# Four graph layers over 64 graphs: column-banded heads, leaky ReLU on ScalarE, merged score and value matmuls, another order of work

## The chip, the cores and the metric

The kernel runs on one core of a Trainium2 chip. The time is that of the device in microseconds, for one execution of the whole program; the figure before is the median of three runs. Beside it stands one profiled execution, from which every row below comes. The core has five engines that run their own instruction streams and wait for one another by semaphores: TensorE (PE, with its weight loads as PEld), VectorE (DVE), ScalarE (ACT), GpSimd (POOL) and SyncE (SP, which here only issues DMAs).

## The reference, cut to what matters

There are 64 graphs of 128 nodes with 128 features. `x` is 64 x 128 x 128, `adj` a 0/1 matrix per graph, `nodemask` is all ones. Four layers follow one another, each as `x = layernorm(x + layer(x))`, with no weights in the norm:

```
L0: two convolutions over the nodes (1 and 17 taps) with batch norm and relu;
    A = exp(-distance of 3-dim projections) * adj;  x_nmp = A @ relu(x @ w_msg.T + b)
    a GRU gate: r, z = sigmoid(...), n = tanh(gi_n + r * gh_n), out = (1 - z) * n + z * x
L1: h = x @ W, 4 heads of 32;  e = e_i[:, None] + e_j[None, :]
    e = where(e > 0, e, 0.2 * e);  e = where(adj > 0, e, -9e15)
    out = softmax(e) @ h
L2: 8 heads of 16: softmax(q k.T / 4, masked by adj) @ v, then @ Wo + bo
L3: h = x @ W.T + b;  att = sigmoid(h @ a1 [rows] + h @ a2 [columns] + att_b) * adj * masks
    att = att / (sum(att) + 1e-8);  out = (att @ h) * mask
```

Everything is fp32. Where the kernel uses bf16 it splits a number into three bf16 pieces, or it moves masks and ones that bf16 holds exactly.

## The kernel before, in words

The graphs are taken in 16 groups of four, called quads. A tile of a quad is 128 partitions x 4 x 128, one bank of PSUM for fp32. There are eight banks with fixed uses: A, B and C for layer 0, D for layer 1, F, G and H for layer 2, I for layer 3.

The program is a software pipeline of 24 steps, all unrolled. In step t every engine goes through its own list in `ORDERS` (lines 64 to 116) by `run` (line 313): an entry `(name, behind, ...)` does the piece `name` for quad t - behind, if there is such a quad. So the four layers of different quads are interleaved, and in each engine's stream the order is exactly that of its list; a piece whose input isn't there blocks what stands behind it. The lists are cyclic: the first entries of one engine's step may belong to the same moment as the last ones of another's. TensorE's list reaches from quad t - 1 (layer 0) to t - 6 (layer 3). Semaphores count events; `nth(q, per, k)` is the value to wait for.

What the change touches, with the lines before:

- **Norms.** `norm_stats` (line 1096) does bn_stats on DVE for each graph, which gives mean and spread of even and odd elements apart. Seven small DVE instructions (lines 1106 to 1114) combine them for the quad to mean and variance plus epsilon. `root` on POOL (line 459) raises that to the power -0.5, and `norm_apply` (line 1116) on DVE subtracts and multiplies for each graph.
- **Layer 1.** `l1_transposes` puts x1 transposed into bank D, ACT copies it to x1T. `l1_scores` (line 653) multiplies with the 8 score vectors `wa`, DVE copies the result and splits e_j into three bf16 pieces. `l1_values` (line 659) multiplies with W, ACT copies it into `h1x`, which has a column of ones for each head. Then, graph by graph: `l1_logits` on TensorE brings mask plus e_j into bank D; on DVE `l1_logits` (line 1202) adds e_i (`zi`), takes the leaky ReLU (`zl`) and the negative maximum; ACT `l1_exp` (line 933); TensorE `l1_turn` transposes the four heads' weights, ACT copies them; TensorE `l1_output` (line 692) multiplies with 32 values and the ones of each head, 33 columns wide, the turned weights being the stationary side; DVE `l1_output` (line 1212) takes the reciprocal of the sums, multiplies, and adds x1 into `y1`. Bank D is the only one for all of it.
- **Layer 2.** Its output (line 758) is already made in bands: `l2_output` writes four heads at a time to partitions 0, 32, 64 and 96, with stationary sides 32 wide; `l2_output_back` turns it.
- **Layer 3.** `l3_scores` (line 793) multiplies x3T with two vectors, DVE copies, negates and splits (line 1257); `l3_values` (line 799) multiplies with W; `l3_rows` (line 807) transposes the pieces in bf16, ACT copies them, `l3_logits` (line 814) adds them over 512 columns with a matmul of ones; ACT `l3_exp` (line 1018) takes exp(-logit); DVE `l3_att` (line 1273) adds one, takes the reciprocal and multiplies with the adjacency, for two graphs at a time; `l3_output` follows per pair.

In TensorE's list the stretch around the closing of the layers is: `l0_close`, `l0_project`, `l2_close`, `l0_messages`, `l2_transposes`, `l2_project`, `l1_transposes`, `l0_distances`. DVE's list ends a step with the norms of layers 1 and 0, `l2_close`, `l2_transposes`, half of `l3_weights`, `l0_apply` and the small pieces that open the next quad.

## Time and profile before

| | us |
|---|---|
| median of 3 runs (1100.72 to 1105.18) | 1103.46 |
| profiled execution | 1105.66 |
| its span | 1103.6 |
| TensorE, a matmul in flight | 947.0 (86%) |
| TensorE, weight loads | 689.3 (62%) |
| VectorE busy | 815.4 (74%) |
| ScalarE busy | 482.0 (44%) |
| GpSimd busy | 242.5 (22%) |

The span is that of the instructions of the profiled execution; its own time is a little longer. A busy share is an average over the filling (to about 270 us), eleven full steps (to about 916) and the draining. The mean granted clock of TensorE is 0.933 of full speed. The chain of waits that ended last gives 66% of the span to TensorE, 21% to DVE, 7% to issuing, 3% to ACT and 2% each to POOL and DMA.

### The profile page before, as it was taken

How to read it: one execution, taken by the hardware profiler on the slowest of the kernel's cores; microseconds unless marked ns; L12 is line 12 of the kernel's file. 1: busy time of each engine (PE TensorE's matmuls, PEld its weight loads, DVE VectorE, ACT ScalarE, POOL GpSimd, SP SyncE). 2: the span in 40 equal slices, each digit the busy share in tenths (PEclk: the TensorE clock that was granted, in tenths of full speed). 3: DMA queues.
4: the chain of work that ended last, by engine and by line, in shares of the span. 5: the costliest groups of instructions: out<-in, count | busy, mean ns of one | idle time of the engine just before them, and what ended most of it. 6: DMA issues, size and time to landing. Idle time of an engine off the chain costs nothing.

```text
span 1103.6 us, 18720 instructions
## 1 busy us (share of the span) xinstructions
PE 947.0 (86%) x6679; PEld 689.3 (62%) x6694; DVE 815.4 (74%) x2478; ACT 482.0 (44%) x1049; POOL 242.5 (22%) x259
## 2 busy tenths in 40 slices
PE   4887979899999999899999998999999997776443
PEld 3574747586767676676767675867676664554332
DVE  3256466667879797978889888979787977765664
ACT  3133334545354545545454546453545443433120
POOL 6011212130404031312213131304040312121010
PEclk8999989999999999999999999999999998778675
DMA  5000301212120404031222222221304030123000
GB/s 132 1 20 1 86 30 50 68 50 68 41 68 12 108 19 101 26 95 33 60 67 60 68 60 68 60 68 48 71 12 105 22 80 29 48 60 88 31 10 19
DMA packets 47074, 59.11 MB, mean 54 GB/s; under 512 B 4961, under 2 KB 43062, under 8 KB 43222
## 3 DMA queue, kind: packets, MB, share of 16 engines
q1 hardware_dynamic: 46198, 57.26, 19.4%
q0 software_dynamic: 304, 0.66, 0.4%
q8 instruction: 53, 0.87, 0.3%
q14 instruction: 39, 0.32, 0.1%
q10 hardware_dynamic: 480, 0.01, 0.0%
HBM read 40.74 MB, written 17.17 MB: 52 GB/s over the span
## 4 chain that ended last, share of the span: by engine, by line
PE 66%; DVE 21%; issue 7%; ACT 3%; POOL 2%; DMA 2%; SPq 0%; POOLq 0%; DVEq 0%; ACTq 0%
PE bankB L602 5%; PE bankC L613 5%; PE bankC L616 4%; PE bankD L695 4%; DVE stats L1100 3%; PE bankD L514 3%; PE bankH L514 3%; PE bankH L767 3%; PE bankF L709 2%; PE bankG L710 2%; DVE x L1119 2%; PE bankH L712 2%; DMA qst<-turn_qk 2%; PE bankB L583 1%; PE bankA L625 1%
## 5 line engine op out<-in xcount | busy, mean ns | idle before, releaser
L462 POOL TENSOR_TENSOR rstd<-ve,half 128x4 f32<-128x4 f32 x64 | 64.7, 1011 | 675.3 <-DVE ve L1114 675.3
L938 ACT ACTIVATE p<-zl,nm 128x128 f32<-128x128 f32 x256 | 81.7, 390 | 82.8 <-DVE nm L1210 82.8
L602 PE MATMUL bankB<-h,tap2T 128*128 128x256 f32 x256 | 80.1, 401 | 0.7 <-ACT ea L892 0.7
L613 PE MATMUL bankC<-wihraw,w2T 128*128 128x256 f32 x288 | 79.9, 389 | 0.0
L695 PE MATMUL bankD<-h1x,p1T 128*128 128x33 f32 x512 | 66.9, 276 | 5.5 <-ACT p1T L945 4.1
L695 PEld LDWEIGHTS bankD<-h1x,p1T 128*128 128x128 f32 x512 | 63.1, 194 | 11.8 <-ACT p1T L945 10.5
L1204 DVE TENSOR_TENSOR zi<-bankD,e 128x512 f32<-128x512 f32 x64 | 44.0, 687 | 31.9 <-PE bankD L683 30.8
L616 PE MATMUL bankC<-wihraw,w2T 128*128 128x256 f32 x256 | 67.0, 385 | 0.0
L945 ACT ACTIVATE p1T<-bankD 128x512 f32<-128x512 f32 x64 | 38.2, 597 | 46.6 <-PE bankD L514 46.6
L1279 DVE RECIPROCAL w2raw<-w2raw 128x256 f32<-128x256 f32 x32 | 56.1, 1753 | 1.1
L1230 DVE TENSOR_REDUCE nm<-bankF 128x4 f32<-128x512 f32 x64 | 44.1, 689 | 16.9 <-PE bankF L733 16.4
L481 POOL TENSOR_TENSOR pieces<-rest,pieces 128x512 bf16<-128x512 f32 x32 | 37.4, 1189 | 82.5 <-ACT pieces L984 82.5
L996 ACT ACTIVATE p2T_even<-bankF 128x512 f32<-128x512 f32 x32 | 19.1, 598 | 78.0 <-PE bankF L755 78.0
L613 PEld LDWEIGHTS bankC<-wihraw,w2T 128*128 128x128 f32 x288 | 48.8, 189 | 4.3
L1240 DVE RECIPROCAL rc<-bankH 128x8 f32<-128x8 f32 x64 | 13.0, 203 | 48.1 <-PE bankH L514 48.1
L616 PEld LDWEIGHTS bankC<-wihraw,w2T 128*128 128x128 f32 x256 | 45.2, 189 | 4.9
L1208 DVE SCALAR_TENSOR_TENSOR zl<-zi 128x512 f32<-128x512 f32 x64 | 46.2, 722 | 2.2
L1230 DVE TENSOR_REDUCE nm<-bankG 128x4 f32<-128x512 f32 x64 | 43.9, 685 | 4.1 <-PE bankG L733 4.0
L1210 DVE TENSOR_REDUCE nm<-zl 128x4 f32<-128x512 f32 x64 | 43.9, 686 | 2.2
L827 PE MATMUL bankI<-h3x,w2raw 128*128 128x129 f32 x128 | 24.9, 325 | 23.3 <-DVE y L1299 16.2
L476 POOL TENSOR_TENSOR rest<-qf,pieces 128x512 f32<-128x512 f32 x32 | 42.6, 1353 | 7.7 <-ACT pieces L979 7.7
L514 PE MATMUL bankD<-ident,p 128*128 128x128 f32 x256 | 39.9, 280 | 4.2 <-ACT p L938 4.1
(292 smaller groups left out, 2489.3 us busy)
## 6 DMA issues: line engine op xcount, KB each, us to landing
turn_qk<-pieces SPq DMA_DIRECT2D x32, 384.0 KB, 3.0
kst<-turn_qk SPq DMA_DIRECT2D x32, 384.0 KB
qst<-turn_qk SPq DMA_DIRECT2D x32, 384.0 KB
x<-in_x SPq DMA_DIRECT2D x16, 256.0 KB, 3.9
adj<-in_adj SPq DMA_DIRECT2D x16, 256.0 KB, 4.2
out<-res SPq DMA_DIRECT2D x16, 256.0 KB, 2.3
kst<-turn_qk SPq DMA_DIRECT2D x16, 128.0 KB
qst<-turn_qk SPq DMA_DIRECT2D x16, 128.0 KB
```

The source lines that it names most:

```text
L462: g_.tensor_tensor(rstd[i][:, :], ve[i][:, :], half[:, :], ALU.pow).then_inc(rstd_r[i], 1)
L514: return nc.tensor.transpose(o, i, ident[0:size, 0:size])
L602: last = mm(both, weights, h1[:, 1, :, j:j + HALF], start=j == 0, stop=j == PAIRS)
L613: last = mm(even, w2T[:, 2 * k, :], hd[:, 0, :, k:k + HALF], start=k == 0, stop=k == PAIRS)
L616: last = mm(odd, w2T[:, 2 * j + 1, :], hd[:, 1, :, j:j + HALF], start=j == 0, stop=j == PAIRS - 1)
L695: last = mm(bD[:, h, 0:D1 + 1], p1T[:, h, :], h1x[:, g, h, :], start=True, stop=True)
L938: last = a_(p1[:, h, :], zl[:, h, :], ACT.Exp, bias=nm1[:, h:h + 1])
L1204: v.tensor_tensor(zi[:, :, :], bD[:, :, :], e1[:, g, 0:H1].unsqueeze(2).to_broadcast([128, H1, 128]), ALU.add).then_inc(S["zi_r"], 1)
L1208: v.scalar_tensor_tensor(zl[:, :, :], zi[:, :, :], SLOPE, zi[:, :, :], ALU.mult, ALU.max).then_inc(S["zl_r"], 1)
L1210: v.tensor_reduce(nm1[:, :], zl[:, :, :], AX.X, ALU.max, negate=True).then_inc(S["nm1_r"], 1)
L1230: v.tensor_reduce(nm2[:, 4 * i:4 * i + 4, g], (bF, bG)[i][:, :, :], AX.X, ALU.max, negate=True).then_inc(S["nm2_r"], 1)
L1279: v.reciprocal(t3[:, at, :], t3[:, at, :]).then_inc(S["d3_r"], 1)
```

## The change

Nothing is computed differently in exact arithmetic, except that the sigmoid is built from other functions and the norm's statistics from another instruction.

- `l1_output` now has the 32 values of a head as stationary side and the turned weights (128 columns) as moving side, and writes each head to its band of 32 partitions of bank D. ACT copies the band tile for each graph to `o1s`; after the fourth graph TensorE turns all four back (`l1_output_back`), and DVE divides and adds x1 for the quad at once. The sums come from the exp's accumulated output (`accum_out`), not from a column of ones.
- Leaky ReLU with the addition of e_i is four ACT instructions of the function Prelu per graph, reading PSUM; DVE only takes the maximum.
- Scores and values of layers 1 and 3 are one matmul each, 136 and 130 columns wide, two graphs at a time in one bank, and ACT (layer 1) or DVE (layer 3) empties the bank between the pairs.
- The rows of layer 3 are an fp32 transpose of the score column broadcast to 128 columns; DVE adds column score and constant; ACT computes tanh, relu(-z), |tanh| and exp(-relu(-z)); DVE forms (|tanh| + 1) * exp * 0.5 * adjacency in two instructions for all four graphs.
- The norms use bn_aggr on DVE per graph; POOL adds epsilon, then takes the power.
- The order lists of all engines are new.

The diff, cut to its core (SP's list, semaphore names, constants and preparation left out in part):

```diff
     "PE": [
+        ("l1_logits", 3, 2), ("l2_output", 5, 0), ("l2_weights", 5, 2, 0), ("l2_weights", 5, 2, 1),
+        ("l0_conv", 2, 12), ("l0_conv", 2, 13), ("l0_conv", 2, 14), ("l2_output_back", 5, 0), ("l0_conv", 2, 15),
+        ("l0_conv", 2, 16), ("l2_output_turn", 5, 0), ("l2_weights", 5, 3, 0), ("l1_turn", 3, 2), ("l2_output", 5, 1),
+        ("l2_weights", 5, 3, 1), ("l0_gate_hn", 2), ("l1_output", 3, 2), ("l2_output_back", 5, 1), ("l0_gate_r", 2),
+        ("l3_transposes", 6), ("l1_logits", 3, 3), ("l2_output_turn", 5, 1), ("l0_gate_z", 2), ("l2_output", 5, 2),
+        ("l0_gate_n", 2), ("l3_values", 6, 0), ("l2_output_back", 5, 2), ("l2_output_turn", 5, 2),
+        ("l0_transposes", 1), ("l1_turn", 3, 3), ("l2_output", 5, 3), ("l3_values", 6, 1), ("l1_output", 3, 3),
+        ("l2_output_back", 5, 3), ("l0_close", 2), ("l1_output_back", 3), ("l0_project", 1), ("l3_rows", 6),
+        ("l2_output_turn", 5, 3), ("l2_close", 5), ("l1_transposes", 2), ("l0_messages", 1), ("l1_values", 2, 0),
+        ("l1_values", 2, 1), ("l2_transposes", 3), ("l0_distances", 1), ("l2_project", 3), ("l2_maximum", 4, 0),
...
     "DVE": [
+        ("l1_scores", 2), ("l0_messages", 1), ("l2_project", 3), ("l3_weights", 6), ("l2_norm", 5),
...
+        ("l2_output", 4, 0), ("l0_mix", 1), ("l0_gate_r", 1), ("l3_close", 6), ("l3_transposes", 5),
+        ("l2_output", 4, 1), ("l0_gate_z", 1), ("l1_logits", 2, 3), ("l0_u", 1), ("l2_output", 4, 2),
+        ("l3_values", 5, 0), ("l0_update", 1), ("l0_transposes", 0), ("l3_values", 5, 1), ("l2_output", 4, 3),
+        ("l0_close", 1), ("l1_output_back", 2), ("l0_apply", 1), ("l1_norm", 2), ("l3_logits", 5), ("l2_close", 4),
+        ("l2_transposes", 2), ("l0_project", 0),
     ],
     "Activation": [
+        ("l0_update", 2), ("l2_output_turn", 5, 2), ("l2_weights", 5, 3, 1), ("l1_turn", 3, 3),
+        ("l2_output_back", 5, 3), ("l0_transposes", 1), ("l1_output", 3, 3), ("l0_project", 1), ("l0_s", 1),
+        ("l2_output_turn", 5, 3), ("l1_transposes", 2), ("l1_values", 2, 0), ("l2_fetch", 4), ("l1_values", 2, 1),
+        ("l2_transposes", 3), ("l3_logits", 6), ("l2_project", 3), ("l0_distances", 1), ("l1_rows", 2),
...
+        ("l2_weights", 4, 1, 1), ("l1_leaky", 2, 2), ("l2_weights", 4, 2, 0), ("l2_output_back", 4, 0),
+        ("l1_exp", 2, 2), ("l2_output_turn", 4, 0), ("l2_weights", 4, 2, 1), ("l0_nmp", 1), ("l1_turn", 2, 2),
...
@@ POOL @@
             def root(i, q):
+                gp.wait_ge(mv_r[i], nth(q, 1, 1))
+                g_.tensor_scalar(ve[i][:, :], mv[i][:, :, 1], EPS, None, ALU.add).then_inc(ve_r[i], 1)
                 gp.wait_ge(ve_r[i], nth(q, 1, 1))
                 g_.tensor_tensor(rstd[i][:, :], ve[i][:, :], half[:, :], ALU.pow).then_inc(rstd_r[i], 1)
@@ TensorE @@
-            def l1_scores(q):
...
-            def l1_values(q):
+            def l1_values(q, r):
+                if r == 0:
+                    pe.wait_ge(S["x1T_r"], nth(q, 1, 1))
+                else:
+                    pe.wait_ge(S["h1x_r"], nth(q, 2, 1))
+                for g in range(2):
+                    last = mm(he1[:, g, :], x1T[:, 2 * r + g, :], w1e[:, :], start=True, stop=True)
                 last.then_inc(S["h1n_ps"], 1)
...
-                    last = mm(bD[:, h, 0:D1 + 1], p1T[:, h, :], h1x[:, g, h, :], start=True, stop=True)
+                    last = mm(bD[D1 * h:D1 * h + D1, 0, :], h1x[:, g, h, :], p1T[:, h, :], start=True, stop=True)
                 last.then_inc(S["u1_ps"], 1)
+
+            def l1_output_back(q):
+                pe.wait_ge(S["u1s_r"], nth(q, QUAD, QUAD))
+                transposes(bD, o1s).then_inc(S["u1n_ps"], 1)
...
+            def l3_values(q, r):
...
+                    last = mm(he3[:, g, :], x3T[:, 2 * r + g, :], w3e[:, :], start=True, stop=True)
...
+            def l3_rows(q):
...
+                    last = transpose(bI[:, g, :], e3[:, g, 0:1].to_broadcast([128, 128]))
@@ ACT @@
+            def l1_leaky(q, g):
+                act.wait_ge(S["z1_ps"], nth(q, QUAD, g + 1))
...
+                for h in range(H1):
+                    last = a_(zl[:, h, :], bD[:, h, :], ACT.Prelu, bias=e1[:, g, h:h + 1], alpha=SLOPE)
+                last.then_inc(S["zl_r"], 1)
...
-                    last = a_(p1[:, h, :], zl[:, h, :], ACT.Exp, bias=nm1[:, h:h + 1])
+                    last = a_(p1[:, h, :], zl[:, h, :], ACT.Exp, bias=nm1[:, h:h + 1], accum_out=den1[:, g, h:h + 1])
...
+            def l1_output(q, g):
+                act.wait_ge(S["u1_ps"], nth(q, QUAD, g + 1))
...
+                a_(o1s[:, g, :], bD[:, 0, :], ACT.Copy).then_inc(S["u1s_r"], 1)
...
+            def l3_logits(q):
+                act.wait_ge(S["l3_r"], nth(q, 1, 1))
...
+                a_(th3[:, :, :], t3[:, :, :], ACT.Tanh, scale=0.5).then_inc(S["th_r"], 1)
+                act.wait_ge(S["th_r"], nth(q, 1, 1))
+                a_(t3[:, :, :], t3[:, :, :], ACT.Relu, scale=-1.0).then_inc(S["mn_r"], 1)
+                a_(th3[:, :, :], th3[:, :, :], ACT.Abs).then_inc(S["ab_r"], 1)
+                act.wait_ge(S["mn_r"], nth(q, 1, 1))
+                a_(t3[:, :, :], t3[:, :, :], ACT.Exp, scale=-1.0).then_inc(S["t3_r"], 1)
@@ DVE @@
+                for g in graphs:
+                    last = v.bn_aggr(mv[i][:, g, :], stats[i][:, g, :])
+                last.then_inc(mv_r[i], 1)
...
-                v.tensor_tensor(zi[:, :, :], bD[:, :, :], e1[:, g, 0:H1].unsqueeze(2).to_broadcast([128, H1, 128]), ALU.add).then_inc(S["zi_r"], 1)
-                v.scalar_tensor_tensor(zl[:, :, :], zi[:, :, :], SLOPE, zi[:, :, :], ALU.mult, ALU.max).then_inc(S["zl_r"], 1)
                 v.tensor_reduce(nm1[:, :], zl[:, :, :], AX.X, ALU.max, negate=True).then_inc(S["nm1_r"], 1)
...
+            def l1_output_back(q):
+                dve.wait_ge(S["p1_r"], nth(q, QUAD, QUAD))
+                v.reciprocal(rc1[:, :, :], den1[:, :, :]).then_inc(S["rc1_r"], 1)
+                dve.wait_ge(S["u1n_ps"], nth(q, 1, 1))
...
+                v.tensor_tensor(y1[:, :, :], o1[:, :, :], x1[:, :, :], ALU.add).then_inc(S["y1_r"], 1)
...
+            def l3_att(q):
...
+                v.scalar_tensor_tensor(th3[:, :, :], th3[:, :, :], 1.0, t3[:, :, :], ALU.add, ALU.mult).then_inc(S["sg_r"], 1)
+                v.scalar_tensor_tensor(att3[:, :, :], th3[:, :, :], 0.5, adjT[:, place(q):place(q, QUAD), :], ALU.mult, ALU.mult).then_inc(S["att3_r"], 1)
...
+            def l0_apply(q):
+                if later(q):
+                    dve.wait_ge(S["y1_r"], nth(q, 1, 0))
+                norm_apply(0, q, x1, bC, S["x1_r"])
```

## Rows read from the trace of the kernel before

**Rows 1.** The page: span, then each engine's busy us (share), instructions.

```profile
span 1103.6 us, 18720 instructions
PE 947.0 (86%) x6679; PEld 689.3 (62%) x6694; DVE 815.4 (74%) x2478; ACT 482.0 (44%) x1049; POOL 242.5 (22%) x259
```

**Rows 2.** Stretches: length, busy PE, PEld, DVE, ACT, POOL; clock, DMA share, GB/s.

```profile
386.40:444.80 58.40, 55.48 (x417) 40.88 (x417) 49.96 (x154) 29.56 (x66) 14.21 (x14) 1.00 0.23 61
503.30:563.30 60.00, 57.05 (x417) 42.05 (x418) 50.00 (x155) 29.60 (x66) 14.21 (x14) 0.97 0.22 59
...
391.00:396.00 5.00, 3.36 (x21) 2.31 (x20) 4.83 (x17) 3.29 (x6) 2.68 (x4) 1.00 0.07 29
...
513.00:518.00 5.00, 5.00 (x27) 3.97 (x25) 3.77 (x9) 0.77 (x2) 1.00 (x2) 0.67 0.00 0
```

**Rows 3.** Timeline of PE, 386 to 395: start us, duration, instruction, [idle before, releaser].

```profile
387.95 0.60 PE L514 MATMUL bankC<-ident,yT 128*128 128x128 f32 x4 [0.69 <-ACT s1T L1015]
...
393.66 0.66 PE L514 MATMUL bankH<-ident,x 128*128 128x128 f32 x4 [0.96 <-DVE x L1119]
395.00 1.13 PE L709 MATMUL bankF<-x2T,wq 128*128 128x512 f32 x2 [0.69 <-ACT x2T L950]
```

**Rows 4.** Groups of PE instructions by shape: count, busy us, mean ns, idle before.

```profile
L695 PE MATMUL bankD<-h1x,p1T 128*128 128x33 f32 x512 | 66.9, 276 | 5.5 <-ACT p1T L945 4.1
...
L796 PE MATMUL bankI<-w3a,x3T 128*128 128x2 f32 x128 | 17.6, 260 | 0.7 <-ACT x3T L1011 0.7
```

**Rows 5.** Timeline of PE, 421.8 to 424.7 us.

```profile
421.83 0.60 PE L514 MATMUL bankD<-ident,p 128*128 128x128 f32 x4
422.26 0.38 PE L753 MATMUL bankG<-ident,mask 128*128 128x512 bf16 x1
422.48 0.39 PE L755 MATMUL bankG<-qst,kst 115*128 115x128 bf16 x4
422.80 0.65 PE L767 MATMUL bankH<-p2T_even,v2x 128*32 128x128 f32 x16
423.37 0.39 PE L753 MATMUL bankF<-ident,mask 128*128 128x512 bf16 x1
423.60 0.39 PE L755 MATMUL bankF<-qst,kst 115*128 115x128 bf16 x4
423.82 1.03 PE L695 MATMUL bankD<-h1x,p1T 128*128 128x33 f32 x8
424.69 0.38 PE L753 MATMUL bankG<-ident,mask 128*128 128x512 bf16 x1
```

**Rows 6.** Groups of DVE instructions by shape.

```profile
L1279 DVE RECIPROCAL w2raw<-w2raw 128x256 f32<-128x256 f32 x32 | 56.1, 1753 | 1.1
L1208 DVE SCALAR_TENSOR_TENSOR zl<-zi 128x512 f32<-128x512 f32 x64 | 46.2, 722 | 2.2
...
L1204 DVE TENSOR_TENSOR zi<-bankD,e 128x512 f32<-128x512 f32 x64 | 44.0, 687 | 31.9 <-PE bankD L683 30.8
...
L1100 DVE BATCH_NORM_STATS2 stats<-bankC 128x6 f32<-128x128 f32 x64 | 14.2, 285 | 0.3 <-PE bankC L514 0.3
...
L1110 DVE TENSOR_SCALAR mv<-mom 128x4 f32<-128x4 f32 x64 | 10.9, 170 | 2.2
```

**Rows 7.** Timeline of DVE: layer 0's statistics and its apply in one step.

```profile
390.19 0.89 DVE L1100 BATCH_NORM_STATS2 stats<-bankC 128x6 f32<-128x128 f32 x4
...
395.97 1.36 DVE L1119 TENSOR_SCALAR x<-bankC,mv,rstd 128x128 f32<-128x128 f32 x4
```

**Rows 8.** Groups of ACT instructions by shape.

```profile
L938 ACT ACTIVATE p<-zl,nm 128x128 f32<-128x128 f32 x256 | 81.7, 390 | 82.8 <-DVE nm L1210 82.8
...
L1006 ACT ACTIVATE o2T<-bankH 128x128 f32<-128x128 f32 x64 | 17.4, 272 | 40.6 <-PE bankH L514 39.3
...
L862 ACT ACT_TABLE_LOAD x1 | 1.3, 1283 | 7.9 <-issue 7.9
```

**Rows 9.** The power of the norms on POOL.

```profile
L462 POOL TENSOR_TENSOR rstd<-ve,half 128x4 f32<-128x4 f32 x64 | 64.7, 1011 | 675.3 <-DVE ve L1114 675.3
```

More of the change, by code:

```diff
@@ L832, in _ @@
                          l0_gate_z=l0_gate_z, l0_gate_n=l0_gate_n, l0_close=l0_close, l1_transposes=l1_transposes,
-                         l1_scores=l1_scores, l1_values=l1_values, l1_rows=l1_rows, l1_logits=l1_logits, l1_turn=l1_turn,
-                         l1_output=l1_output, l2_transposes=l2_transposes, l2_project=l2_project, l2_maximum=l2_maximum,
+                         l1_values=l1_values, l1_rows=l1_rows, l1_logits=l1_logits, l1_turn=l1_turn,
+                         l1_output=l1_output, l1_output_back=l1_output_back, l2_transposes=l2_transposes, l2_project=l2_project, l2_maximum=l2_maximum,
                          l2_rows=l2_rows, l2_weights=l2_weights, l2_output=l2_output, l2_output_back=l2_output_back, l2_output_turn=l2_output_turn,
-                         l2_close=l2_close, l3_transposes=l3_transposes, l3_scores=l3_scores, l3_values=l3_values,
-                         l3_rows=l3_rows, l3_logits=l3_logits, l3_output=l3_output))
+                         l2_close=l2_close, l3_transposes=l3_transposes, l3_values=l3_values,
+                         l3_rows=l3_rows, l3_output=l3_output))
         @block.scalar
```

214 lines of the change are left out of this document (86 added, 128 removed), and 52 rows, old and new, of the table ORDERS.

## The prediction

> **What bounds the kernel now.** First the page's engine line [rows 1]: of a span of 1103.6 us TensorE has a matmul in flight for 947.0, VectorE (DVE) is busy 815.4, ScalarE (ACT) 482.0, GpSimd (POOL) 242.5. Then the table of stretches [rows 2], cut at the kernel's own beat: one step of the pipeline (four graphs in each of the layers) takes 58.4 to 58.6 us in nine of the eleven full steps (the first row is one) and 60.0 in the other two (the second row is one). In such a step TensorE is busy 55.48 us and idle 2.92; DVE 49.96, ACT 29.56. So a step is TensorE's own work plus about 3 us of waits. Third, the timeline of TensorE [rows 3] says where these lie: 0.69, 0.96 and 0.69 us, 2.34 of the 2.92, all within nine microseconds (386 to 395), and in that place DVE is busy 4.83 us of 5 [rows 2]. So each step has a knot where DVE, which over the step has time to spare, is for a while the engine that decides: it closes layer 0, 1, 2 and the sigmoid of layer 3 one after the other there. The change has to be priced in both: less work in TensorE's 55.5 us, and what becomes of the knot.
>
> **TensorE's work, per step.** [Rows 5] give the prices at the full clock, read from start to start, since durations overlap: four fp32 transposes 0.43 us (421.83 to 422.26), a 512-wide bf16 matmul or four of 128 0.22 (423.60 to 423.82), the eight instructions of l1_output of one graph 0.87 (423.82 to 424.69), and the sixteen of l2_output, which write column bands of 32, 0.57 (422.80 to 423.37), so 0.285 for eight.
> - l1_output of four graphs becomes banded: 4 x (0.87 - 0.285) = 2.34 saved. The output now is transposed and must be turned back: 4 transposes per step, 0.43. Net -1.91.
> - l1_scores and l3_scores go, 8 instructions each per step. They have a moving side of 8 and 2 columns, but [rows 4] show 260 ns for one with 2 columns against 276 for one with 33: the weights' load sets the pace, so each group costs as l1_output did, 0.87. Together -1.74.
> - The values' matmuls grow from 128 to 136 and 130 columns. By columns at most 6% of 0.87 and 2%: +0.07.
> - l3_rows turns from bf16 to fp32 (0.22 to 0.43), l3_logits' matmul of 0.22 goes: 0.
> - Sum: -3.58 us per step.
>
> Each banded group starts late: the bf16 group before it starts at 422.48 and needs 0.22, the banded one starts at 422.80, so 0.10 passed [rows 5]; behind it nothing is lost. Four more groups: +0.4, between 0 (the 0.10 may be a wait for the exponentials) and 0.8 (if it is paid on leaving as well). The Trainium skill, "TensorEngine Tiling (Array Packing)", section Key Properties, says that changing the tiling mode drains TensorE, and so speaks against bands in groups as small as these. The gap in the row is of that sign; if a drain were some 0.3 us at both ends, four groups would give back 2.4 us and the banding nothing. The row of a banded group followed at once by a bf16 one says that it isn't. So TensorE's own part is -3.2 per step.
>
> **DVE, per step.** Gone: zi and zl of four graphs, (687 + 722) ns x 4 = 5.6 us; the sigmoid's two reciprocals of 1753 ns with their companions, from about 4.9 to 1.4 for two 512-wide instructions, -3.5 [rows 6]; the small steps of the four norms, seven of about 0.16 each [rows 6], become four bn_aggr. That operation is in no row; between 0.08 (a small one's spacing) and 0.28 (that of the bn_stats beside it, on 128 columns) each; I take 0.1, four to a norm, so -0.4 per norm, and plus 0.3 per norm at the upper end. DVE falls from 50 to about 38 us. None of this counts by itself; it counts where DVE holds TensorE, in the knot.
>
> **ACT, per step.** Added: leaky ReLU of four graphs, 16 activations like the exp's (390 ns each, so 1.2 to 1.3 us per graph [rows 8]), four copies of 272 ns, two more 512-wide activations in layer 3 than the eight smaller ones weigh, about +0.6. The exp now also writes its sum. No row shows what that costs: 0 at the low end, 0.39 (another activation of the same shape) at the high one; I take 0.14, half of the shortest activation shown (272 ns), as it moves one number. ACT rises from 29.6 to about 38.5 us of 57, no bound in total. For leaky ReLU a rule speaks against the move: the Trainium skill, "ScalarE: Activation LUTs", Rules for kernel authors, wants relu and max on VectorE. By the rows four activations of 0.39 stand against 1.41 us on DVE, a draw in time; what decides here is which engine holds TensorE, and in the knot that is DVE.
>
> **The knot after.** I walk it from the close of layer 0. Before, DVE started these statistics at 390.19 and the apply at 395.97 [rows 7], 5.8 us, as the two other norms, y2 and a pair of the sigmoid came between. After: statistics 0.89, bn_aggr 0.4, then l1_output_back, placed ahead of the apply: reciprocal 0.2, two 512-wide instructions at 0.69 = 1.6, then the apply 1.36 = 4.25. Ahead of the statistics DVE has, since yT was done, the adjacency copy and mask (0.9), one half of layer 3's values (0.5), l2_output (0.45), so 6.1 from l0_close to the new l1_transposes. TensorE has in between l0_close 0.43, l1_output_back 0.43, l0_project 1.72, l3_rows 0.43, a turn 0.14 and l2_close 0.87 = 4.0. Wait: 2.1. Next, the second pair of merged values has to wait till ACT has emptied the bank: 0.4 + latencies = 0.65. x2 then comes 3.8 us behind x1 (statistics and aggregate 1.3, POOL's root, now two instructions, the 1011 ns one [rows 9] and a small one, 1.4, apply 1.1) while TensorE has 2.9 with that wait: 0.8. l0_distances waits for the two scalings of DVE behind x2: 0.4. Outside the knot the exp of graph 3 with the tanh and an exp ahead of l2_output (5,3): 0.4, and at the start of the step leaky and exp of graph 2 with an exp of layer 2 between them: 0.3. Sum 4.65, start to start. The three waits of before, in the same measure (a group's duration ends 0.17 to 0.3 after the next could start), are 3.0. So waits grow by 1.65 (estimate; from -1, if bn_aggr and the sums are nearly free, to +4).
>
> **The sum.** 58.4 - 3.2 + 1.65 = 56.85 us per step, -1.55. Eleven full steps and the halves of the filling and draining ones, sixteen steps' worth of work: -25. In the drain each layer's chain loses the reciprocal pair (2 x 2.4 us, of which one stood on the path) and the three-way split of layer 3, gains ACT's four 512-wide steps; I take -1 for each of the last five steps, -5. Own time of the profiled execution 1105.66 (2.1 beyond its span) less 30 = 1075.7; the median of the runs is 1103.46, 2.2 lower, so 1073. The DMAs are the same; only the output's write now goes out ahead of the row maxima, when its data have long been there: 0.
>
> **The rivals.**
> - *The whole of TensorE's saving arrives.* If the new order leaves waits of 3 us as before: 16 x 3.2 + 5 = 56, 1047. For it: DVE has 12 us less per step, and all waits of before hang on DVE. Against: the new l1_output_back stands as one block ahead of x1. Chance 0.26.
> - *The clock takes it back.* In 513 to 518, right behind the knot, the granted clock was 0.67 in one step (a part at 1.2 GHz, the rest at 2.4), and that step took 60.0 instead of 58.4 [rows 2]. With more idle in the knot it may fall in each step: 14 x 1.6 = 22, 1095. For it: TensorE's idle time ahead of it grows. Against: with 1.64 us idle of 5 [rows 2] it stayed at 1.00 in most steps. Chance 0.10.
> - *ACT becomes what TensorE waits for: slower.* On two graphs in a step (the third and the fourth) leaky ReLU and exp stand ahead of TensorE's l1_turn and of the emptying of layer 2's banks, with no more than 0.5 us of slack by my walk. Each 0.1 us that writing a sum costs beyond my 0.14 is 8 x 0.1 = 0.8 us per step. From 0.33 us each the gain is gone; at 0.5 each the step is 56.85 + 2.9 = 59.7, and the time 1103.5 + 21 - 5 = 1119. Chance 0.08.
> - *The functions don't share a table.* The trace loads tables three times in all, 1283 ns each [rows 8], with exp, tanh, relu and square mixed. Leaky ReLU is not among what it shows. If its table were another, 8 loads per step, 10.3 us of ACT, of which at least 5 in TensorE's way: 1073 + 80 = 1153. The Trainium skill, "ScalarE: Activation LUTs", Table sets, lists tanh, relu and abs with exp and doesn't speak of the leaky form. Chance 0.04.
>
> **How the numbers follow.** The forecast has 0.52, with its own range of 1057 to 1090. Range for 8 in 10: 1038 to 1098, down through the first rival and up through the clock's; the two slower cases and the edges are left out. A change of under 0.5% (5.5 us) can't be told from none. Faster by more: 0.52 + 0.26 and most of the clock's case, less what the forecast loses at its upper edge, 0.80; same 0.08; slower 0.12.
>
> **What would show it.** Right: the l1_output group some 0.3 us from start to start for eight instructions; 256 fewer matmul instructions in the scores' lines; TensorE's busy time per step near 52.5 us; DVE near 38, ACT near 39; the longest wait of TensorE at the transposes of x1, released by DVE. Wrong: ACT as the releaser of most of TensorE's idle time; a gap of 0.2 us or more on both sides of each banded group; table loads in the steps; the granted clock below 0.9 in the steady steps; a step under 55.5 us (then my walk overrates the knot).

## The result, and the profile after

The changed kernel takes 1045.5 us (median of 4 runs, 1041.4 to 1049.2) against 1102.1 us for the kernel before (4 runs, 1098.1 to 1105.2): a ratio of 0.949, interval 0.944 to 0.954. It is 56.6 us faster, where the forecast was 30, and falls beside the rival "the whole of TensorE's saving arrives" (1047). Executions of one kernel with a lower mean granted clock take longer, and the ratios leave out those that are over 1.5% above the fastest of their kernel. All numbers below come from the profiled execution (span 1043.3 us).

The page of the changed kernel, span and engine line, to be read against [rows 1]:

```profile
span 1043.3 us, 18599 instructions
PE 890.2 (85%) x6486; PEld 618.5 (59%) x6486; DVE 607.1 (58%) x1903; ACT 595.6 (57%) x1625; POOL 252.4 (24%) x319
```

DVE lost 208 us of work and ACT gained 114, yet the span fell by 60, near TensorE's 57: the engine that is nearly always busy still keeps the time. Two full steps, columns as in [rows 2]: an ordinary one, and the one of ten with a lower clock:

```profile
458.07:513.50 55.43, 52.25 (x404) 36.84 (x403) 37.25 (x118) 36.56 (x101) 14.81 (x18) 1.00 0.25 64
800.03:857.15 57.12, 53.94 (x407) 37.69 (x407) 37.21 (x118) 36.57 (x102) 14.82 (x18) 0.97 0.22 56
```

A step is 55.43 us against 58.43 before (58.40 in the row of [rows 2]): TensorE's busy time 52.25 against 55.48 (-3.23), its idle time 3.18 against 2.92 (+0.26). The 3.18 us lie in five waits, shown in brackets at the end of their lines; the timeline of TensorE in that step of the changed kernel, to be read against [rows 3]:

```profile
480.06 0.33 PE L512 MATMUL bankH<-ident,o 128*128 128x128 f32 x1 [0.63 <-DVE o L1240]
...
483.48 0.60 PE L512 MATMUL bankC<-ident,yT 128*128 128x128 f32 x4
...
488.15 1.16 PE L782 MATMUL bankH<-wo,o2T 128*128 128x128 f32 x8 [1.37 <-ACT o2T L1017]
489.15 0.60 PE L512 MATMUL bankD<-ident,x 128*128 128x128 f32 x4
...
491.65 0.73 PE L657 MATMUL bankD<-w1e,x1T 128*128 128x136 f32 x4 [0.49 <-ACT h1e L918]
492.86 0.66 PE L512 MATMUL bankH<-ident,x 128*128 128x128 f32 x4 [0.47 <-DVE x L1121]
493.72 1.13 PE L581 MATMUL bankB<-sbm,sa 67*128 67x128 f32 x8 [0.21 <-DVE sbm L1151]
```

The longest stands one piece ahead of where it was forecast: at the closing of layer 2 (L782), not at the transposes of x1 (489.15). What DVE does meanwhile, from layer 0's last piece yT through its statistics to x1, against [rows 7]:

```profile
482.28 0.69 DVE L1196 SCALAR_TENSOR_TENSOR yT<-tT,r1T 128x512 f32<-128x512 f32 x1
...
484.66 0.88 DVE L1110 BATCH_NORM_STATS2 stats<-bankC 128x6 f32<-128x128 f32 x4
485.58 0.38 DVE L1115 BATCH_NORM_AGGREGATE mv<-stats 128x2 f32<-128x6 f32 x4
...
486.92 0.69 DVE L1216 TENSOR_TENSOR y<-o,x 128x512 f32<-128x512 f32 x1
487.65 1.36 DVE L1121 TENSOR_SCALAR x<-bankC,mv,rstd 128x128 f32<-128x128 f32 x4
```

From the statistics (484.66) to the end of x1 (489.01) are 4.35 us without a hole; the walk said 4.25. x1 is ready 0.14 us before TensorE takes it. At the other end, yT is complete at 482.97, and TensorE turns it 0.5 us later, at 483.48: it is still at other work when DVE delivers.

Where the 60.3 us of span went can be read from the starts of the 16 instructions on DVE (one per quad) that write the output. The first: 307.5 before, 301.1 after (-6.4). The next ten intervals: 587.7 before, 556.0 after (-31.6; nine of them 55.43 to 55.44). From the eleventh output to the end: 208.5 before, 186.2 after (-22.3). A stretch of that drain, the interval from the twelfth to the thirteenth output, in the table of stretches of the kernel before:

```profile
954.73:1005.73 51.00, 36.27 (x261) 25.83 (x260) 33.84 (x109) 18.00 (x42) 10.34 (x10) 0.73 0.22 58
```

and of the changed kernel:

```profile
909.71:952.06 42.35, 29.02 (x238) 18.32 (x238) 23.72 (x84) 19.83 (x51) 10.66 (x13) 0.84 0.27 70
```

Groups of instructions by shape of the changed kernel, for the terms of the forecast [rows 4, 6, 8, 9]:

```profile
L690 PE MATMUL bankD<-p1T,h1e 128*32 128x128 f32 x512 | 27.5, 287 | 2.2 <-ACT p1T L949 2.1
...
L932 ACT ACTIVATE zl<-bankD,h1e 128x128 f32<-128x128 f32 x256 | 73.4, 378 | 29.5 <-PE bankD L678 29.5
L942 ACT ACTIVATION_READ_ACCUMULATOR p<-zl,nm 128x1 f32 x256 | 48.1, 188 | 0.0
...
L458 POOL TENSOR_SCALAR ve<-mv 128x4 f32<-128x4 f32 x64 | 14.7, 230 | 587.6 <-DVE mv L1115 586.7
L460 POOL TENSOR_TENSOR rstd<-ve,half 128x4 f32<-128x4 f32 x64 | 66.4, 1037 | 5.3
```

and one banded group with its neighbours, the timeline of TensorE, to be read against [rows 5]:

```profile
460.53 0.39 PE L754 MATMUL bankF<-qst,kst 115*128 115x128 bf16 x4
460.85 0.42 PE L690 MATMUL bankD<-p1T,h1e 128*32 128x128 f32 x8
461.20 0.39 PE L752 MATMUL bankG<-ident,mask 128*128 128x512 bf16 x1
```

From start to start it is 0.32 to the banded group. The bf16 group needs 0.22 [rows 5], so 0.10 us pass before the eight banded instructions, which then take 0.35 from start to start, and nothing is lost behind them.

### The profile page after: what moved, and what is told of

Read it like the earlier page. It is cut to its first block, busy times and chain, and to the rows that moved or that the text cites. A ratio compares the mean times of both kernels' runs of the same rounds, so it can differ in the third digit from the quotient of the medians.

```text
span 1043.3 us, 18599 instructions
## 1 busy us (share of the span) xinstructions
PE 890.2 (85%) x6486; PEld 618.5 (59%) x6486; DVE 607.1 (58%) x1903; ACT 595.6 (57%) x1625; POOL 252.4 (24%) x319
## 4 chain that ended last, share of the span: by engine, by line
PE 65%; DVE 19%; issue 5%; ACT 4%; DMA 3%; POOL 3%; SPq 0%; DVEq 0%; POOLq 0%; ACTq 0%
PE bankB L600 6%; PE bankC L611 6%; PE bankC L614 5%; DVE x L1121 3%; PE bankH L766 3%; DVE stats L1110 3%; PE bankD L512 3%; PE bankH L512 2%; PE bankD L690 2%; PE bankF L752 2%; PE bankB L581 2%; PE bankF L708 2%; PE bankG L752 2%; POOL rstd L460 2%; PE bankI L819 2%
## 5 line engine op out<-in xcount | busy, mean ns | idle before, releaser
L458 POOL TENSOR_SCALAR ve<-mv 128x4 f32<-128x4 f32 x64 | 14.7, 230 | 587.6 <-DVE mv L1115 586.7
L942 ACT ACTIVATE p<-zl,nm 128x128 f32<-128x128 f32 x256 | 99.4, 390 | 22.6 <-DVE nm L1206 22.6
L932 ACT ACTIVATE zl<-bankD,h1e 128x128 f32<-128x128 f32 x256 | 73.4, 378 | 29.5 <-PE bankD L678 29.5
L942 ACT ACTIVATION_READ_ACCUMULATOR p<-zl,nm 128x1 f32 x256 | 48.1, 188 | 0.0
L494 POOL TENSOR_TENSOR aT<-ea,adjT 128x512 f32<-128x512 f32 x16 | 20.3, 1269 | 99.8 <-ACT ea L884 99.8
L600 PEld LDWEIGHTS bankB<-h,tap2T 128*128 128x128 f32 x256 | 41.8, 198 | 3.0 <-ACT ea L884 1.3
L1110 DVE BATCH_NORM_STATS2 stats<-y 128x6 f32<-128x128 f32 x192 | 41.5, 278 | 0.6
L956 ACT ACTIVATE o1s<-bankD 128x128 f32<-128x128 f32 x64 | 17.8, 278 | 38.9 <-PE bankD L690 37.3
L1121 DVE TENSOR_SCALAR x<-y,mv,rstd 128x128 f32<-128x128 f32 x128 | 35.6, 342 | 7.0 <-POOL rstd L460 7.0
L1185 DVE SCALAR_TENSOR_TENSOR uT<-tT,bankA 128x512 f32<-128x512 f32 x16 | 11.0, 687 | 48.7 <-PE bankA L638 48.7
```

The source lines that it names most:

```text
L600: last = mm(both, weights, h1[:, 1, :, j:j + HALF], start=j == 0, stop=j == PAIRS)
L932: last = a_(zl[:, h, :], bD[:, h, :], ACT.Prelu, bias=e1[:, g, h:h + 1], alpha=SLOPE)
L942: last = a_(p1[:, h, :], zl[:, h, :], ACT.Exp, bias=nm1[:, h:h + 1], accum_out=den1[:, g, h:h + 1])
L1110: last = v.bn_stats(stats[i][:, g, :], src[:, g, :])
L1121: last = v.tensor_scalar(dst[:, g, :], src[:, g, :], mv[i][:, g, 0:1], rstd[i][:, g:g + 1], ALU.subtract, ALU.mult)
```

## The experiments

All but one are built from the changed kernel by the edit shown, which is cut to its core; ratios are to the kernel before. The changed kernel itself stands at 0.949 [0.944, 0.954] and 55.43 us per step. A step is read from the starts of two output writes.

### Undoing the parts: bands, aggregated statistics, sigmoid

**Bands.**

```diff
-mm(bD[D1 * h:D1 * h + D1, 0, :], h1x[:, g, h, :], p1T[:, h, :], ...)
+mm(bD[:, 0, D1 * h:D1 * h + D1], p1T[:, h, :], h1x[:, g, h, :], ...)
```

> Starts from the changed kernel. Only l1_output's matmuls are turned round: the turned weights are the stationary side again (128 columns), the 32 values of a head the moving side, written to 32 columns of bank D; the copy and the turn back of the band tile stay, so the layer's output is not the reference's. Measured after the change: a banded group 0.35 us start to start plus 0.10 ahead of it, against 0.87. Theory A (TensorE's work counts where it stands outside the knot, DVE decides inside it): three of the four groups of a step lie outside, +1.25 us per step, +20 us, 1065. Theory B (every microsecond of TensorE's work counts): +1.7 per step, +27, 1072. Theory C (changing the tiling mode gives back what the bands save): within 5 us of the changed kernel.

Ratio 0.961 [0.959, 0.963], step 56.72 (+1.29). The same eight instructions with 128-wide stationary sides, timeline of TensorE in this kernel:

```profile
492.55 0.98 PE L690 MATMUL bankD<-h1e,p1T 128*128 128x32 f32 x8
```

A group saves 0.87 [rows 5] - 0.35 - 0.10 = 0.42 by being banded, three of them 1.26; the expectation's theory A, in which three of the four count, holds. The trace shows where the fourth goes. It is the row above, just ahead of the knot (at 482.85 in the changed kernel), and this is TensorE from there on:

```profile
489.86 0.33 PE L512 MATMUL bankH<-ident,o 128*128 128x128 f32 x1 [0.64 <-DVE o L1240]
...
498.29 1.16 PE L782 MATMUL bankH<-wo,o2T 128*128 128x128 f32 x8 [1.37 <-ACT o2T L1017]
...
502.66 0.66 PE L512 MATMUL bankH<-ident,x 128*128 128x128 f32 x4
```

From the first to the second line it is 8.43 us for 8.09 in the changed kernel, so TensorE loses 0.34; from the second to the third 4.37 for 4.71, so it gets the 0.34 back, and the wait for x2 (0.47) is gone. Over the step its busy time grew by 1.61 (53.86), all four groups, and its idle time fell by 0.32. "TensorEngine Tiling (Array Packing)" of the Trainium skill, Key Properties, has TensorE drain at a change of tiling mode; what the rows here show of it is no more than the 0.10 us in front, which a group of eight earns back four times.

**Statistics.** The seven small DVE instructions of before in place of four bn_aggr and POOL's addition.

```diff
-for g in graphs:
-    last = v.bn_aggr(mv[i][:, g, :], stats[i][:, g, :])
+v.tensor_tensor(mom[i][:, 0, :], mean_e, mean_o, ALU.add)
+v.tensor_tensor(mom[i][:, 1, :], mean_e, mean_o, ALU.subtract)
...
+v.scalar_tensor_tensor(ve[i][:, :], mv[i][:, 1, :], 0.25, mv[i][:, 2, :], ALU.mult, ALU.add)
```

> Starts from the changed kernel. The norms' aggregate is the old chain of seven small DVE instructions (0.78 us) in place of four bn_aggr (0.38), and POOL's first instruction (0.23 us) goes. Theory A (in the knot DVE decides): two of the four norms lie in the knot, +0.4 each less what POOL gives back at the second: +0.4 to +0.8 us per step, +6 to +13 us, 1052 to 1059. Theory B (TensorE's work alone counts): 0, within 3 us of the changed kernel.

Ratio 0.965 [0.961, 0.970], step 56.50 (+1.07). TensorE's waits in the knot of one step of this kernel (timeline):

```profile
494.01 1.16 PE L781 MATMUL bankH<-wo,o2T 128*128 128x128 f32 x8 [1.37 <-ACT o2T L1016]
495.44 0.66 PE L511 MATMUL bankD<-ident,x 128*128 128x128 f32 x4 [0.27 <-DVE x L1127]
498.00 0.73 PE L656 MATMUL bankD<-w1e,x1T 128*128 128x136 f32 x4 [0.49 <-ACT h1e L917]
499.45 0.66 PE L511 MATMUL bankH<-ident,x 128*128 128x128 f32 x4 [0.72 <-DVE x L1127]
```

DVE works 2.08 us more per step (39.33 for 37.25), half a microsecond per norm. That brings a wait for x1 that was not there and lengthens that for x2. From the closing of layer 2 to the distances (500.31) are 6.30 us for 5.57, so two of the four norms, those in the knot, cost 0.73; 0.31 more comes ahead of the row maxima (507.16), where the third stands. The sum is above theory A's 0.8, and theory B's 0 is refuted: the part of the change that looked smallest is worth nearly as much as the bands.

**Sigmoid.** From exp on ACT and two half-size reciprocals on DVE, as before, in the new order.

```diff
+v.tensor_scalar(t3[:, at, :], t3[:, at, :], 1.0, BIG, ALU.add, ALU.min)
+v.reciprocal(t3[:, at, :], t3[:, at, :])
+last = v.tensor_tensor(att3[:, at, :], t3[:, at, :], adjT[...], ALU.mult)
-v.scalar_tensor_tensor(th3[:, :, :], th3[:, :, :], 1.0, t3[:, :, :], ALU.add, ALU.mult)
-v.scalar_tensor_tensor(att3[:, :, :], th3[:, :, :], 0.5, adjT[...], ALU.mult, ALU.mult)
```

> Starts from the changed kernel. Layer 3's sigmoid is exp on ACT (one instruction in place of four) and, on DVE, add one, reciprocal, times adjacency in two halves, 4.9 us in place of 1.35, at the same place of the order, just ahead of layer 2's norm and the row maxima. Theory A: the row maxima come 3.5 us later and TensorE, which puts a matmul group behind each, waits for most of it: +2.5 to +3.5 us per step, +40 to +55, 1085 to 1100. Theory B (TensorE's work alone counts): DVE has 18 us to spare per step, 0, 1045. The drain alone would lose some 5 to 15 us in either.

Ratio 0.998 [0.995, 1.002]: with this one part undone the whole gain is gone. (Its ten executions took 1096.0 to 1118.3 us; the median of all is 1109.4, a ratio of 1.003. The profiled one took 1115.7.) The longest row of TensorE's waits (total us, times, longest):

```profile
PE bankI L820 <- DVE w2raw L1279: 48.4, 15, 6.5
```

and one of these waits, in the timeline of the step at full clock:

```profile
583.41 0.71 PE L820 MATMUL bankI<-h3x,w2raw 128*128 128x129 f32 x4 [2.92 <-DVE w2raw L1279]
```

So TensorE stands at l3_output, which the new order has early in the step, until DVE has the weights. That is not where the expectation had it (at the maxima). The table of stretches shows a second loss, over one step with the full clock and one without:

```profile
548.87:607.80 58.93, 52.70 (x408) 36.68 (x407) 41.24 (x123) 34.85 (x99) 14.80 (x18) 1.00 0.23 59
487.28:548.87 61.59, 55.20 (x408) 38.48 (x406) 41.52 (x122) 34.97 (x99) 14.82 (x18) 0.94 0.23 57
```

At the full clock the step is 3.5 us longer than the changed kernel's, theory A's upper bound, and 2.9 of them are the wait above; where the clock falls, another 2.7 go. Of the ten steps of this execution only one kept the full clock. What the old sigmoid would cost at another place of the lists was not tried.

The three effects, 1.3 + 1.1 + 3.5 = 5.9 us, are twice the 3.0 that the whole change brought per step. So they are not shares of the gain: each is a part's worth within an order that was written for it. Leaky ReLU on ACT and the merged matmuls were not undone by themselves. What the merge brings is known only as a part of TensorE's 3.23 us, and that leaky ReLU on ACT brings anything is not shown.

### The order

The new pieces with the order lists of before (new pieces placed beside those that they replace).

```diff
-ORDERS = {...}   # of the changed kernel
+ORDERS = {...}   # of the kernel before, l1_leaky ahead of l1_exp, l1_output behind l1_turn, ...
```

> Starts from the changed kernel. All its pieces, in the order lists of the kernel before, with the new pieces put where the ones they stand for were (leaky ReLU ahead of its exp, the band tile's copy behind the output, the turn back behind the close of layer 0, the sigmoid's end where the second pair's reciprocal was). Theory A (the new parts give the gain by TensorE's work, 3.2 us per step, the order only keeps the waits from growing): waits grow by 1 to 4 us per step, 1060 to 1105. Theory B (the parts alone give it, any order with the same neighbours does): within 8 us of the changed kernel. Theory C (the order is the gain): 1095 or more.

Ratio 1.167 [1.162, 1.171]; steps of 72 to 76 us. Only theory C, with its open "1095 or more", holds the 1294 us, and no theory foretold such a loss. TensorE's waits in total:

```profile
PE bankA L520 <- ACT h L816: 66.5, 14, 6.0
PE bankH L458 <- DVE o L1186: 40.6, 50, 2.0
PE bankD L458 <- ACT p L888: 33.1, 33, 2.7
PE bankI L765 <- DVE w2raw L1226: 31.7, 16, 5.3
```

The first row has a plain reason: ACT's new sigmoid piece, four activations over 512 columns and waiting for layer 3's rows, stands ahead of layer 0's copy `h`. One piece moved tests that.

```diff
 "Activation": [..., ("l2_output_turn", 5, 3),
-    ("l3_logits", 6), ("l0_project", 1), ("l0_s", 1), ("l2_fetch", 4), ("l2_transposes", 3),
+    ("l0_project", 1), ("l0_s", 1), ("l2_fetch", 4), ("l2_transposes", 3), ("l3_logits", 6),
```

> The kernel of old_order (new pieces in the order lists of before), with one piece moved: ACT's four sigmoid activations (l3_logits) behind its copy of x2T instead of ahead of layer 0's copy h. In old_order TensorE waited 66.5 us for that h in 14 steps, 4.7 each. Theory A (one misplaced piece makes most of the loss): the step of 72 to 76 us falls by 4 or more, ratio 1.10 to 1.12. Theory B (the lists are misfitted all over: exp with leaky ReLU ahead of banks, the bank of o, the sigmoid): other waits take its place, the step falls by under 2 us, ratio 1.14 or more, and the waits for DVE's o and ACT's p grow.

Ratio 1.096 [1.093, 1.099]; steps of 65.6 to 67.7. Theory A holds. The first row is gone, the third and the fourth stay as they were, and the second all but does:

```profile
PE bankH L458 <- DVE o L1186: 40.4, 50, 2.0
```

So one piece in the wrong place made 0.07 of the 0.22 between this kernel and the changed one. With the old lists, as fitted here, the new pieces lose 10 to 17%, more than the whole change gains. The old pieces in the new order, all together, were not run, nor were other ways of fitting the new pieces into the old lists.

### ACT's slack

Prelu also writes its sums, 16 more accumulator reads per step.

```diff
-a_(zl[:, h, :], bD[:, h, :], ACT.Prelu, bias=e1[...], alpha=SLOPE)
+a_(zl[:, h, :], bD[:, h, :], ACT.Prelu, bias=e1[...], alpha=SLOPE, accum_out=junk1[:, h:h + 1])
```

> Starts from the changed kernel. The leaky ReLU's sixteen activations per step write their sums too (into a tile that nobody reads), as the exp's do. A read of the accumulator lasts 188 ns in the trace and moves the next activation by 0.09: +1.5 us of ACT per step, 0.38 on each graph's chain. Theory A (ACT has slack; TensorE waits for DVE's knot): within 4 us of the changed kernel, 1049 or less. Theory D (ACT's chain of leaky ReLU and exp is on TensorE's path for the third and fourth graph of a step): +0.76 per step, +12 us, 1057 or more.

Ratio 0.949 [0.945, 0.954], step 55.45: nothing. ACT ran the read 256 times more (its groups by shape):

```profile
L933 ACT ACTIVATION_READ_ACCUMULATOR zl<-bankD,h1e 128x1 f32 x256 | 54.7, 214 | 0.0
```

The rival in which ACT becomes the bound had its price wrong (a sum moves the next activation by 0.09 us, not 0.14 or more) and its slack too: twice as many sums cost nothing (theory A).

### The knot: which wait ends last

The longest wait, 1.37 us for ACT's copy o2T, has an obvious cure: on ACT that copy stands behind two activations of layer 0 (`l0_s`). In the next three kernels something is moved for DVE, and in two of them ACT's copy as well ("swap"):

```diff
 # swap (ACT)
-("l0_project", 1), ("l0_s", 1), ("l2_output_turn", 5, 3),
+("l0_project", 1), ("l2_output_turn", 5, 3), ("l0_s", 1),
 # x1_two_swap (DVE), with x1 double-buffered
-("l0_close", 1), ("l1_output_back", 2), ("l0_apply", 1),
+("l0_close", 1), ("l0_apply", 1), ("l1_output_back", 2),
 # n_first (TensorE, DVE; ACT in keeping)
-("l0_gate_z", 2), ("l2_output", 5, 2), ("l0_gate_n", 2), ...
+("l0_gate_n", 2), ("l2_output", 5, 2), ("l0_gate_z", 2), ...
-("l0_u", 1), ("l2_output", 4, 2), ("l3_values", 5, 0), ("l0_update", 1),
+("l0_u", 1), ("l0_update", 1), ("l2_output", 4, 2), ("l3_values", 5, 0),
```

> Starts from the changed kernel. x1 has two buffers, so that DVE applies layer 0's norm ahead of l1_output_back, and ACT copies the last turned output of layer 2 ahead of the two small activations of l0_s, so that l2_close isn't late. Theory A (the knot is bound by DVE's work as a whole: x1 can't start before POOL's root, 0.35 us earlier than now, and x2 stays behind the same instructions): TensorE's wait moves from l2_close to x2 and the step stays, 0 to -0.4 us per step, 0 to -6 us. Theory B (the prediction's words: l1_output_back as a block ahead of x1 decides): -1.0 to -1.4 us per step, -16 to -22 us, 1027.

Ratio 0.987 [0.983, 0.990]. Six of ten steps take 58.8 us, 3.4 more than in the changed kernel, and four take 60.1 to 60.4 with a still lower clock. TensorE's waits in total, and the table of stretches at one knot and behind it:

```profile
PE bankD L513 <- DVE o L1214: 29.7, 15, 3.3
PE bankH L513 <- DVE x L1122: 17.9, 12, 3.5
```

```profile
502.00:506.00 4.00, 1.96 (x16) 1.56 (x15) 2.62 (x7) 1.91 (x4) 3.69 (x6) 1.00 0.08 28
506.00:510.00 4.00, 2.48 (x20) 2.08 (x17) 3.69 (x15) 2.03 (x4) 1.27 (x2) 1.00 0.00 0
510.00:514.00 4.00, 3.50 (x14) 2.38 (x15) 2.73 (x9) 3.18 (x7) 0.00 (x0) 0.72 0.00 0
```

Both theories missed: x1 comes early, but the transposes of x1 also need bank D, which DVE's l1_output_back frees, and that now stands behind. TensorE's idle time grew by 1.5 of the 3.4 us; its busy time, 54.1 for 52.25, says that the rest is the clock, which fell to 0.72 behind the emptier knot.

> Starts from the changed kernel. TensorE makes the gate n ahead of gate z, so that DVE's u, ACT's tanh and the block of DVE behind it start 2.6 us earlier, where DVE sat idle for 3.2 us waiting for gate n; DVE does l0_update ahead of the third output of layer 2, and l0_close, the turn and two ACT pieces move accordingly. Theory A (the knot begins with u and is DVE's work from there): it ends 1.5 to 2.6 us earlier, TensorE's idle 3.18 us per step falls to 0.6 to 1.7: -1.5 to -2.5 us per step, -24 to -40 us, 1005 to 1022. Theory B (TensorE's waits are of many causes and close up elsewhere): within 8 us of the changed kernel.

Ratio 0.950 [0.947, 0.954], step 55.97 (+0.54): theory A, 1.5 to 2.5 us less, is missed, and the wait of 1.37 stays as it was. yT is complete 1.9 us earlier in the step, but the statistics behind it start 0.54 us later (488.21), because DVE now waits for the second half of layer 3's values. This edit put that piece behind the closing of layer 0 in TensorE's list and left it ahead in DVE's (timeline of DVE):

```profile
487.04 0.16 DVE L1261 COPY e<-bankI 128x4 f32<-128x4 f32 x1 [1.18 <-PE bankI L799]
```

So this kernel says little on what an earlier yT is worth.

> The order of n_first, and ACT copies the last turned output of layer 2 ahead of the two small activations of l0_s. Theory A: l2_close comes up to 1.4 us earlier, but x1 and x2 don't: within 5 us of n_first. Theory B: the wait for that copy (1.37 us in each step of the changed kernel) is on the path by itself: -15 to -22 us against n_first.

Ratio 0.949 [0.946, 0.952], step 55.97, the same. In total over the program, n_first's TensorE waited 18.4 us for o2T; with the swap 6.0, and these two rows grow in its place (that of bank D was 6.9):

```profile
PE bankD L512 <- DVE x L1121: 12.4, 16, 2.6
PE bankH L512 <- DVE x L1121: 10.4, 15, 3.5
```

The wait moved to the next piece. ACT's copy was the last releaser in that place; without it TensorE waits nearly as long for x1 and x2, so DVE's chain from yT to x2 is as long. In the changed kernel the swap by itself was not run; there x1 is ready only 0.14 us before it is taken, so no more than that could come at x1.

### Taking work out of the knot

If that is so, DVE work has to leave it. In the changed kernel DVE copies the turned adjacency and makes its mask just ahead of the statistics (0.68 + 0.42 us, at 482.89), and is idle for 3.2 us at 475.7, with bank B free.

```diff
 # adj_keep: TensorE, then DVE (l0_transposes split in two)
-("l0_gate_z", 2), ("l2_output", 5, 2), ("l0_gate_n", 2),
+("l0_gate_z", 2), ("l0_adj", 1), ("l2_output", 5, 2), ("l0_gate_n", 2),
-("l1_logits", 2, 3), ("l0_u", 1), ..., ("l0_update", 1), ("l0_transposes", 0), ("l3_values", 5, 1),
+("l1_logits", 2, 3), ("l0_adj", 0), ("l0_u", 1), ..., ("l0_update", 1), ("l3_values", 5, 1),
 # adj_early: also
-("l0_adj", 1), ("l2_output", 5, 2), ("l0_gate_n", 2),
+("l0_adj", 1), ("l0_gate_n", 2), ("l2_output", 5, 2),
```

> The changed kernel, with DVE's copy of the turned adjacency and its mask (0.68 + 0.42, about 1.0 us) and TensorE's four transposes for them (0.43) taken out of the knot: on TensorE they stand right behind gate_z, on DVE behind the maxima of graph 3, where DVE is idle for 3.2 us; on TensorE l2_output of graph 2 goes behind gate_n, so that gate_n starts no later. Theory A (the knot is DVE's own work from the closing of layer 0 to the scalings): x1 comes about 1.0 us earlier behind yT, but TensorE's closing of layer 2 (ACT's copy o2T stands behind layer 0's own copies, which come only 0.43 earlier) holds the transposes of x1, so 0.4 to 0.8 us of the 55.4 go: step 54.6 to 55.0, ratio to the kernel before 0.935 to 0.943. Theory B (DVE's work is covered, what binds is the way over ACT's copy o2T at 488.15): step unchanged within 0.2, ratio 0.947 to 0.951. Theory C (TensorE's 0.43 only moves ahead of gate_n, and DVE's 1.0 between the maxima and u delays u): step 55.8 or more, ratio 0.953 or more.

Ratio 0.957 [0.952, 0.962], step 56.36: worse by 0.9, the figure of theory C but not its cause, as adj_keep below shows. The reason is the l2_output that was moved so that gate_n should not be late. ACT waited for it with its exp and gates behind, and DVE for ACT (timelines of ACT and of DVE):

```profile
481.33 0.38 ACT L1015 ACTIVATE u2s<-bankH 128x256 f32<-128x256 f32 x1 [3.46 <-PE bankH L768]
```

```profile
484.46 0.69 DVE L1192 TENSOR_TENSOR uT<-x0T,nT 128x512 f32<-128x512 f32 x1 [1.29 <-ACT nT L911]
```

> As adj_early, with ACT's copy o2T of graph 3 also set ahead of layer 0's two activations sa. Theory A: the copy no longer holds the closing of layer 2, and the whole 1.0 us of DVE's work arrives: step 54.3 to 54.6, 0.3 to 0.6 below adj_early's, ratio 0.930 to 0.938, with DVE's x (L1121) as the releaser of the transposes of x1. Theory B: here the step falls by 0.5 or more against adj_early, which itself gained nothing. Theory C: both at 55.8 or above. The scalings of DVE for the distances wait for ACT's sa, which comes 0.3 us later; if that decides, it is no better than adj_early.

Ratio 0.966 [0.960, 0.972]: worse again. One step of this kernel that kept the full clock takes 56.35, just as adj_early's, so the swap again changes nothing; the other nine take 58.0 to 59.4, and the clock makes that: in those of 58.04 TensorE is busy 54.44 us for 52.75 and idle 3.60 in both (table of stretches: a knot, and behind it):

```profile
382.94:386.94 4.00, 3.40 (x27) 2.87 (x25) 3.90 (x15) 2.82 (x5) 3.84 (x6) 1.00 0.05 18
386.94:390.94 4.00, 2.81 (x21) 2.19 (x20) 3.59 (x13) 2.78 (x6) 1.07 (x2) 1.00 0.00 0
390.94:394.94 4.00, 4.00 (x12) 2.11 (x11) 2.62 (x5) 2.04 (x5) 0.00 (x0) 0.57 0.00 0
```

> adj_early without moving l2_output: TensorE's order is gate_z, the adjacency's four transposes (0.43), l2_output of graph 2, gate_n, and no piece of ACT is touched. In adj_early ACT was idle 3.46 us for that moved l2_output, because its copy u2s stands ahead of exp, zT and nT, and DVE then waited 1.29 us for nT; from yT to the end of x1's scaling that kernel took 5.1 us on DVE against 6.0 in the changed kernel, so the knot itself had become shorter. Theory A (the 0.9 us of the knot are real, the moved l2_output cost more than they gave): the wait for nT goes, gate_n and yT come 0.43 later than in the changed kernel, the transposes of x1 are still held by ACT's copy o2T 5.7 us behind yT, the waits for x2 (0.47) and for the distances (0.2) go: step 55.43 + 0.43 - 0.67 = 55.2, between 54.9 and 55.5; ratio 0.942 to 0.950. Theory B (the adjacency's place is itself the fault: 1.1 us of DVE between the maxima and u, and 0.43 on TensorE ahead of gate_n, each delay yT): step 55.9 or more, ratio above 0.952.

Ratio 0.940 [0.938, 0.943], 1038.4 us: the fastest kernel of this study, 0.9% below the changed one by the ratios and 0.6% by the spans of the two profiled executions (1036.6 and 1043.3). Step 55.04, within theory A's range. TensorE's waits in one step of it, timeline:

```profile
485.20 1.16 PE L784 MATMUL bankH<-wo,o2T 128*128 128x128 f32 x8 [1.37 <-ACT o2T L1019]
...
488.70 0.73 PE L659 MATMUL bankD<-w1e,x1T 128*128 128x136 f32 x4 [0.49 <-ACT h1e L920]
489.36 0.66 PE L512 MATMUL bankH<-ident,x 128*128 128x128 f32 x4
```

The wait for x2, 0.47, is gone, and that is the gain (55.43 - 55.04 = 0.39); the one for o2T stays, and now x1 is ready 0.7 us before it is taken. Here the swap would have something to give; that was not tried.

## Why the prediction was right, and where it was off

The direction held, and so did the greater part of the mechanism: TensorE does 3.2 us less per step. The size forecast was about half of the measured one, mostly because the added waits were charged too high.

- **TensorE's own work, -3.2.** Measured -3.23 of busy time [rows 2]. The weight loads fell by 208 in count: 256 of the scores and 16 of layer 3's logits, less the 64 that turn the output back. Bands at 0.35 with 0.10 in front: forecast 0.285 and 0.10.
- **DVE 50 to 38, ACT 29.6 to 38.5.** Measured 37.3 and 36.6. Four bn_aggr take 0.38 us (taken 0.4), a sum moves the next activation by 0.09 (taken 0.14), the two POOL instructions 1.27 (taken 1.4). Each lay near the value taken, a little to the cheap side; the first two had been bounded from both sides by neighbouring rows.
- **The knot's waits, +1.65: the step that failed.** Measured +0.26 of idle time. In the walk's own measure, start to start, the waits after are 1.5 (closing of layer 2), 0.7, 0.7 and 0.4 in the knot and 0.8 at the turned output of graph 2: 4.1 where 4.65 was forecast. The two that were forecast outside (0.4 and 0.3) did not come, one of 0.8 that was not forecast did; x1's was 1.5 for 2.1. Those of before are 3.4 in that measure, where 3.0 was taken: a fourth of 0.4, at the turned output of graph 2, was left out. So some +0.7 stands there for +1.65. The walk of DVE was good to 0.1 us (4.35 for 4.25, and 6.1 from yT to the end of x1, as forecast). The walk of what TensorE does beside it was not: it let TensorE start on yT at once, and TensorE starts 0.5 us later (483.48 for 482.97), which is nearly all of the 0.6 by which x1's wait was too long. The other 0.5 of the miss is TensorE's own work, which in this measure came to -3.7; the parts, with the measured 0.35 per band group, would give only -2.9. Some of the rest are gaps of up to 0.3 us in the kernel before that the walk took for work: its four transposes at 387.95 [rows 3] take 0.70 from start to start (the next line starts at 388.65), the same ones at 483.48 in the changed kernel 0.43. Which parts brought the rest is not settled. The step became 55.43 for 56.85, and the text had said that under 55.5 the walk overrates the knot.
- **Sixteen steps and the drain.** Sixteen times the missing 1.42 are 22.7 of the 26.6 us that the forecast fell short. The drain was put at five steps' worth of -1 beside its share of steps; from the eleventh output it shrank by 22.3 in all. TensorE's busy time accounts for 11.8 of them (126.7 to 115.0), and part of that is clock: in the stretch shown the granted clock is 0.84 for 0.73. With the sigmoid undone the drain was 13.8 us longer, with the bands undone 4.9, with the statistics 2.5; the first of these runs had a lower clock all through, so how much of the 13.8 is DVE's chain and how much clock stays open.
- **The rivals.** "The whole of TensorE's saving arrives" gave 1047 with the right count, 16 times what a step's work loses. It had 0.26; what spoke against it, l1_output_back as one block ahead of x1, is there, but idle time grew by only 0.26 us per step in all. The clock did not take it back in the changed kernel (one slower step of ten, for two before), but it did in part in three of its variants (x1_two_swap, adj_early_swap and reciprocal), so the rival was real. Against ACT as the bound speaks sum_twice, with 1.5 us more of ACT per step at no cost. No table load came into the steps: three in all, as before.
- **What would show it.** Two signs pointed wrong. The longest wait is not at the transposes of x1 and not released by DVE, and ACT is named as releaser for 1.86 of TensorE's 3.18 us of idle time, which the text had listed as evidence against it. The swaps show, for the 1.37 of the copy o2T, that this is the name of the last to come: DVE comes right behind. The other 0.49, for h1e, had been forecast (0.65). A third sign, a step under 55.5, came true, and says what it was meant to say: the walk overrates the knot. "ScalarE: Activation LUTs" of the Trainium skill, Rules for kernel authors, would have kept max and relu on VectorE; the rows give four Prelu at 378 ns against 687 + 722 ns on DVE, a tie in time. That the tie should go to the engine that is not in the knot is an argument; no run here undid it.
